# Router weights made stationary in a graph network's node update: four transposed tiles stream past them at a time

## The edit

In the node update the operands of the router product change places. The eight weight columns become stationary, and the transposed tiles are gathered four at a time in one buffer of 512 columns and stream past them. This gives logits with the experts on the partitions, [8 x 512], which ScalarE copies to SBUF and TensorE turns back, tile by tile, with small matmuls against an 8x8 identity. VectorE then reads four tiles' logits in one operation. The 49th tile goes alone. The transposed tiles, the logits and the turned logits each use one buffer (index 0) only.

```diff
--- before.py
+++ after.py
@@ -880,16 +880,18 @@
         std = sb("std", [P, 2, 1])
         row = sb("row", [P, 4, XROW])
         xn = sb("xn", [P, 2, D])
-        xT = sb("xT", [P, 2, D])
+        xT = sb("xT", [P, 2, KC, 4 * P])
+        rT = sb("rT", [NX, 2, 4 * P])
         ps_t = [ps(f"t{i}", [P, D]) for i in range(2)]
-        ps_r = [ps(f"r{i}", [P, NX]) for i in range(2)]
+        ps_r = [ps(f"r{i}", [NX, 4 * P]) for i in range(2)]
+        ps_q = [ps(f"q{i}", [P, 4, NX]) for i in range(2)]
         weights_in = sem("weights_in")
         tile_in = [sem(f"tile_in{i}") for i in range(4)]
         row_out = [sem(f"row_out{i}") for i in range(4)]
         den_ready, averaged = sem("den_ready"), sem("averaged")
         added, moments, std_ready, xn_ready = sem("added"), sem("moments"), sem("std_ready"), sem("xn_ready")
-        transposed, copied, routed, routes_read, ordered = (sem("transposed"), sem("copied"), sem("routed"),
-                                                            sem("routes_read"), sem("ordered"))
+        transposed, copied, routed, routes_copied = sem("transposed"), sem("copied"), sem("routed"), sem("routes_copied")
+        routes_turned, routes_read, ordered = sem("routes_turned"), sem("routes_read"), sem("ordered")
         exists = below(NT)
         block = ctx.enter_context(nc.Block())
 
@@ -963,9 +965,11 @@
                 dve.tensor_scalar(xn[:, s], row[:, r, 0:D], row[:, r, D:D + 1], row[:, r, D + 1:XROW],
                                   ALU.subtract, ALU.mult).then_inc(xn_ready, 1)
 
-            def keep_routes(i, s):
-                dve.wait_ge(routed, i + 1)
-                dve.tensor_tensor(c.route[:, bass.ds(i * NX, NX)], ps_r[s][:, :], brb[:, :], ALU.add).then_inc(routes_read, 1)
+            def keep_routes(k, s, n=4):
+
+                dve.wait_ge(routes_turned, k + 1)
+                dve.tensor_tensor(c.route[:, bass.ds(k * 4 * NX, n * NX)].rearrange("p (t e) -> p t e", e=NX), ps_q[s][:, 0:n],
+                                  brb[:, :].unsqueeze(1).broadcast_to([P, n, NX]), ALU.add).then_inc(routes_read, 1)
 
             denominator(0, 0, 0)
             denominator(1, 1, 0)
@@ -981,11 +985,12 @@
                     normalise(i + 1, (r + 1) % 4)
                 if exists(i + 2):
                     find_moments(i + 2, (r + 2) % 4)
-                if not isinstance(i, int) or i > 0:
-                    keep_routes(i - 1, (r + 1) % 2)
+                if r == 2 and (not isinstance(k, int) or k > 0):
+                    keep_routes(k - 1, 0)
 
             tiles(dve, link, NT, 4, step)
-            keep_routes(NT - 1, (NT - 1) % 2)
+            keep_routes(NT // 4 - 1, 0)
+            keep_routes(NT // 4, 0, 1)
 
         @block.scalar
         def _(act):
@@ -993,22 +998,31 @@
                 act.wait_ge(moments, i + 1)
                 act.activation(std[:, r % 2], row[:, r, D + 1:XROW], ACT.Sqrt, bias=c.eps[:, 0:1]).then_inc(std_ready, 1)
 
-            def copy(i, s):
+            def copy(i, r, k):
+
                 act.wait_ge(transposed, i + 1)
-                wait(act, routed, i - 1)
-                act.copy(xT[:, s], ps_t[s][:, :]).then_inc(copied, 1)
+                wait(act, routed, k)
+                act.copy(xT[:, 0, :, r * P:(r + 1) * P], ps_t[r % 2][:, :].rearrange("p (k n) -> p k n", k=KC)).then_inc(copied, 1)
+
+            def copy_routes(k, n=4):
+                act.wait_ge(routed, k + 1)
+                wait(act, routes_turned, k)
+                act.copy(rT[:, 0, 0:n * P], ps_r[0][:, 0:n * P]).then_inc(routes_copied, 1)
 
             root(0, 0)
             root(1, 1)
-            copy(0, 0)
+            copy(0, 0, 0)
 
             def step(i, r, k):
                 if exists(i + 2):
                     root(i + 2, (r + 2) % 4)
                 if exists(i + 1):
-                    copy(i + 1, (r + 1) % 2)
+                    copy(i + 1, (r + 1) % 4, k + (r + 1) // 4)
+                if r == 3:
+                    copy_routes(k)
 
             tiles(act, None, NT, 4, step)
+            copy_routes(NT // 4, 1)
 
         @block.tensor
         def _(pe):
@@ -1019,22 +1033,36 @@
                     ins = pe.transpose(ps_t[s][:, k * P:(k + 1) * P], xn[:, s, k * P:(k + 1) * P], c.ident[:, :])
                 ins.then_inc(transposed, 1)
 
-            def route(i, s):
-                pe.wait_ge(copied, i + 1)
-                wait(pe, routes_read, i - 1)
-                for k in range(KC):
-                    ins = pe.matmul(ps_r[s][:, :], xT[:, s, k * P:(k + 1) * P], wr[:, k], start=k == 0, stop=k == KC - 1)
+            def route(k, n=4):
+
+                pe.wait_ge(copied, 4 * k + n)
+                wait(pe, routes_copied, k)
+                for c4 in range(KC):
+                    ins = pe.matmul(ps_r[0][:, 0:n * P], wr[:, c4], xT[:, 0, c4, 0:n * P], start=c4 == 0, stop=c4 == KC - 1)
                 ins.then_inc(routed, 1)
+
+            def turn_routes(k, n=4):
+                pe.wait_ge(routes_copied, k + 1)
+                wait(pe, routes_read, k)
+                for t in range(n):
+                    ins = pe.matmul(ps_q[0][:, t], rT[:, 0, t * P:(t + 1) * P], c.ident[0:NX, 0:NX], start=True, stop=True)
+                ins.then_inc(routes_turned, 1)
 
             pe.wait_ge(weights_in, 32)
             transpose(0, 0)
 
             def step(i, r, k):
+                if r == 3:
+                    route(k)
                 if exists(i + 1):
                     transpose(i + 1, (r + 1) % 2)
-                route(i, r % 2)
+                if r == 1 and (not isinstance(k, int) or k > 0):
+                    turn_routes(k - 1)
 
             tiles(pe, None, NT, 4, step)
+            turn_routes(NT // 4 - 1)
+            route(NT // 4, 1)
+            turn_routes(NT // 4, 1)
 
 
 def route_phase(nc, c, f, W1, b1, W2, b2):
```

## What the kernel has to compute

```python
x = x + _L0_gnn_ref(_layernorm(x), src, dst, ...)     # (6250, 512)
...
xf = _layernorm(x)                                     # in the expert layer
router_logits = xf @ Wr + br                           # Wr is 512 x 8
topk_logits, topk_idx = jax.lax.top_k(router_logits, 1)
```

## The kernel as it stood

| | |
|---|---|
| median of 3 runs | 1880.2 us (1876.04 to 1881.46) |
| the profiled execution's own time | 1880.1 us |
| its span in the trace | 1878.3 us |
| TensorE (matmul / weight load) busy | 82% / 67% |
| VectorE busy | 66% |
| GpSimd busy | 57% |
| ScalarE busy | 32% |
| router matmuls (L1026) | 392 records, first at 1436.3 us, last at 1575.5 us |

### One profiled run, no edit

One profiled execution on the slowest core, in us unless ns is written; L12 is line 12 of the kernel. 1 busy time (PEld: TensorE's weight loads), 2 busy tenths in 40 slices (PEclk: granted clock), 3 DMA queues, 4 the chain that ended last, 5 costly groups with the idle time before them and its releaser, 6 DMA issues. The chain is left out here.

```text
span 1878.3 us, 41647 instructions
## 1 busy us (share of the span) xinstructions
PE 1548.3 (82%) x9493; PEld 1252.8 (67%) x9494; DVE 1241.8 (66%) x3355; ACT 610.4 (32%) x2088; POOL 1076.6 (57%) x1206
## 2 busy tenths in 40 slices
PE   1999956887979797888979788888786995599996
PEld 0788835775868676677767676767665885366664
DVE  5566645776768676766867676767565997655553
ACT  0111133443434343344444343344332331022221
POOL 3000007777777777777767676767645884444442
PEclk9999977999989898989989898999896555699998
DMA  5344407777777777878778676878666997433331
GB/s 147 114 129 133 135 34 211 215 216 223 221 222 221 222 228 224 230 207 228 225 217 227 193 220 186 227 209 228 190 150 188 274 276 252 145 126 122 120 118 46
DMA packets 129151, 352.14 MB, mean 187 GB/s; under 512 B 21729, under 2 KB 25827, under 8 KB 128445
## 3 DMA queue, kind: packets, MB, share of 16 engines
q0 software_dynamic: 76608, 252.16, 47.9%
q1 hardware_dynamic: 52124, 94.87, 15.6%
HBM read 295.15 MB, written 54.47 MB: 186 GB/s over the span
## 5 line engine op out<-in xcount | busy, mean ns | idle before, releaser
L625 POOL DMA_INDIRECT msg_rows<-node_table,msg_index x840 | 797.3, 949 | 239.7 <-issue 227.1
L805 PE MATMUL msg_ps_sum<-msg_message,msg_hot 128*128 128x260 f32 x3328 | 839.0, 406 | 77.8 <-issue 56.7
L805 PEld LDWEIGHTS msg_ps_sum<-msg_message,msg_hot 128*128 128x128 f32 x3328 | 645.5, 200 | 204.2 <-issue 106.0
L665 DVE TENSOR_TENSOR msg_message<-msg_rows,msg_ps_chain 128x2048 f32<-128x2048 f32 x208 | 473.8, 2278 | 2.2 <-issue 2.0
L664 DVE TENSOR_SCALAR msg_message<-msg_ps_chain 128x32 f32<-128x32 f32 x208 | 39.9, 192 | 258.4 <-PE msg_ps_sum L805 225.2
L266 PE MATMUL nod_ps_v<-proj,nod_xT 128*128 128x264 f32 x784 | 183.7, 388 | 0.0
L706 ACT COPY msg_hotT<-msg_ps_chain 128x512 bf16<-128x512 bf16 x212 | 124.0, 585 | 152.1 <-PE msg_ps_chain L781 123.1
L713 ACT COPY msg_stage<-logit 128x48 bf16 x848 | 161.4, 232 | 21.5 <-issue 7.8
L647 DVE TENSOR_SCALAR msg_hot<-msg_lane,step_dst 128x128 bf16<-128x128 bf16 x856 | 163.8, 268 | 2.6 <-issue 2.5
L266 PEld LDWEIGHTS nod_ps_v<-proj,nod_xT 128*128 128x128 f32 x784 | 146.2, 191 | 22.8
L790 PEld LDWEIGHTS msg_ps_chain<-msg_stage,msg_hotT 128*128 128x128 bf16 x2544 | 92.0, 96 | 85.0 <-ACT msg_hotT L706 48.3
(11 more groups left out here) (184 smaller groups left out, 1537.7 us busy)
## 6 DMA issues: line engine op xcount, KB each, us to landing
msg_rows<-node_table,msg_index POOLq DMA_INDIRECT x840, 4.2
node_table<-nod_row SPq DMA_DIRECT2D x49, 260.0 KB, 2.1
sums<-msg_out SPq DMA_DIRECT2D x49, 260.0 KB
upd_agg<-sums SPq DMA_DIRECT2D x49, 260.0 KB, 3.6
x_rows<-upd_row SPq DMA_DIRECT2D x49, 257.0 KB, 4.0
nod_xt<-in_x SPq DMA_DIRECT2D x48, 256.0 KB, 2.7
upd_xt<-in_x SPq DMA_DIRECT2D x48, 256.0 KB, 4.5
w<-in_L_ffn_W SPq DMA_DIRECT2D x16, 512.0 KB, 10.4
```

The lines of the kernel that those rows point to most:

```text
L625: pool.indirect_dma_start(out=rows[:, r, j], out_offset=None, in_=table, in_offset=bass.IndirectOffsetOnAxis(ap=index[:, r, j:j + 1], axis ...
L665: dve.tensor_tensor(message[:, b, :, 0:D].rearrange("p g (h f) -> p g h f", h=H), rows[:, q, :, 0:D].rearrange("p g (h f) -> p g h f", h=H ...
L805: ins = pe.matmul(ps_sum[:, half * BANK:][:, bass.ds(at, SUM // 2)], hot[:, q, j], message[:, q % 2, j, half * (SUM // 2):(half + 1) * (SU ...
```

## Forecast, written ahead of the run

VectorE was taken to set the pace, with a new closed loop making it wait: (4.8 + 6 - 7.3 - 0.75) x 12 = +33 us, less a little on VectorE, giving 1910 us, range 1882 to 1938.

## On the chip

Slower: a run takes 1.3% more time than it did.

| | before | after |
|---|---|---|
| median (4 runs each) | 1878.1 us | 1902.2 us (1895.6 to 1907.0) |
| ratio, 95% interval | | 1.0126 (1.0087 to 1.0165) |
| profiled execution / its span | 1880.1 / 1878.3 us | 1899.9 / 1898.1 us |
| VectorE's first to last normalisation in the node update | 1432.3 to 1569.9: 137.6 us | 1430.2 to 1587.0: 156.8 us |
| last normalisation to the routing phase's first read of the logits | 6.8 us | 10.5 us |

A forecast was written before the change was run, and what follows sets the result against it.

The forecast's parts named there:

- The removed routing matmuls: TensorE in the node update: routing, 1.71 us a tile, runs behind VectorE's next tile, so removing it frees nothing on the path.
- A closed loop: Node update: routing waits for the fourth tile's copy; next transposes, ScalarE's copies and the root for VectorE queue behind it.
- The burst: TensorE's routing R of four tiles, eight passes of 512 columns: 3.8 to 7.3 us, taken as about 6.
- the wait: VectorE's delay in each of 12 groups: new path of 4.8 us plus R, beyond the 7.3 us there.
- fixed steps: Path besides routing: two transpose sets (1.1 each), two copies (0.59), logits copy (0.6), root, reciprocal and handovers (0.8): 4.8 us.
- room: VectorE's time from one normalisation's end to the start of the third after it: 3 x 2.86 - 1.3 = 7.3 us.
- What comes back: About 0.75 us a waiting group: a normalisation without GpSimd beside it takes 0.55 us instead of 1.34.
- the engine that sets the pace: VectorE where the change acts: busy 37.07 of 40 us, eight operations and 2.86 us a tile.
- 36 saved reads: VectorE's 49 reads of logits replaced by 13: about 4 to 5 us saved, estimated from short operations.
- The other side, 1876 us: Node update: denser streaming keeps the clock full, R is 3.8 us, nothing waits, saved reads show; faster given 0.13.

## Afterwards

### Why the prediction was right about the slowdown, and where it was off

The prediction was 1910 us, slower, in 1882 to 1938; measured were 1902.2 us against 1878.1, that is 24 us instead of 30 more.

The main cause: the order of the instructions on two engines, not the amount of work. TensorE now routes four tiles in one uninterrupted burst of eight matmul passes, 4.7 to 6.6 us long. The next transposes stand behind it; on ScalarE the copy of these transposes, and the copy of the logits, stand ahead of the square root that VectorE needs for the tile after next. VectorE waits 27.2 us in all for that root, up to 3.1 us behind a burst, where it waited 0.6 us before. With the root moved ahead of the two copies and nothing else changed, the kernel took 1884.3 us instead of 1902.2; with the burst also parted, so that the transposes run in its middle, it took 1880.4 us against 1878.6 for the kernel before, and the loop over the tiles was as long as before the change (137.0 against 137.6 us). A second buffer for the transposed tiles, with the orders kept, left it at 1901.8 us. With a burst of a quarter of the length, three quarters of the logits' sum being left out, the waits were gone too (0.4 us) and the kernel took 1880.1 us. So order and length make the loss together.

Point by point:

- The removed routing matmuls were said to lie off the path. This holds: TensorE's matmuls are busy 9.87 us in a group of four tiles, where 36.53 us for 14 tiles made 10.4, and nothing came of it.
- A closed loop was forecast from the order of the program: TensorE's burst, then the next transposes, their copy and the logits' copy on ScalarE, and only then the root that VectorE needs. It came so. The Trainium skill, page "TensorE: Matmul & The Clock Gate", section "Architectural detail: the array is 16× 32×32, not 1× 128×128", says that ScalarE and VectorE take their instructions strictly in order. The trace agrees: the variance was ready at 1565.05 us, and the root began at 1568.34, behind the two copies ahead of it, which began at 1567.39 and 1567.87.
- The burst was taken as about 6 us, between 3.8 at the full clock and 7.3 at the lower level. The twelve bursts took 4.71, 5.49, 5.96 and so on up to 6.56 us, and the last 4.92, 6.1 on average.
- The term that was mis-sized is the wait. It was forecast as 4.8 us of fixed steps plus 6 us of burst minus 7.3 us of room, 3.5 us a group or 42 us in all; it was 27.2 us, 0.73 to 3.10 us behind each of ten bursts. Behind the eleventh VectorE waited for the last load, and behind the twelfth only the 49th tile is left. In a late group the fixed steps took 10.54 - 6.55 = 4.0 us (from the end of one normalisation to the start of the third after it, less the burst), not 4.8: the transposes ran at the full clock on both sides of the burst, 0.66 instead of 1.11 us for a tile. In the early groups the burst itself was shorter.
- What comes back was forecast as 0.75 us a group, 9 us; the normalisations became 9.9 us shorter.
- VectorE was taken as the engine that sets the pace, so that its 36 saved reads would give 4 to 5 us. That step failed. With 13 reads instead of 49 and the waits gone (by a quarter of the burst, or by the root moved and the burst parted) the loop took 137.5 and 137.0 us, against 137.6; four tiles in its middle took 11.4 us in both instead of 11.5. In three of four tiles the rows show a ring of GpSimd's two operations and a handover from VectorE instead, 2.8 us long, in the kernel before as well: VectorE's operation on the denominators ends 0.02 to 0.04 us after GpSimd's addition, although it begins 0.2 to 0.4 us before that addition ends. The Trainium skill, page "SBUF — State Buffer", section "SBUF: two separate sides", says that VectorE in its two-port modes and GpSimd share a pair of ports by an exclusive lock, so that the later one blocks. That fits these rows in outline, with a VectorE operation on 8 columns lasting 0.13 to 0.49 us in the changed kernel; no run separated it, so this cause of the ring is argued and not shown.
- The tail was left out of the sum. The last group's logits must be copied, turned and read after the last normalisation, and the 49th tile goes through the same once more: 10.5 us instead of 6.8. The best of these kernels still pays it, with 11.0 us.
- The other side, 1876 us, wanted the clock to stay full through the stage. It did not: in a late group the clock was granted full from about 1566 to 1573 us, with the end of the burst and the light work behind it, and 0.50 again when the next burst began.
- That 24 us came so near to the forecast 30 is in part luck. The wait was put 15 us too high; against that stand some 3 us for saved reads that hardly came, 3.7 us of tail and 1.5 us of a later last load, which the sum did not have.

### What to carry to other kernels

When several small matmuls are gathered into one long burst, look for what stands behind the burst in each engine's program, and whether a short operation that another engine needs stands behind a wait for it; moving one square root gave back 18 of 24 us. An engine that is 93% busy need not set the pace (VectorE did in one tile of four): check what is inside its operations' durations, by what else ends with them, before counting time taken off it as a gain. And count the tail once per change: batching adds the whole chain of the last batch at the end.

### What the runs showed of the hardware

The clock came late for the work that wanted it. In a late group it was 0.50 through 1560 to 1566 us, while 512 columns a pass streamed without a gap (1.06 us a pass at the median of the group's eight, 0.62 at the shortest), and full in the microseconds behind, with TensorE busy 0.27 of one of them. The first burst of the stage was over in 4.71 us and the eleventh took 6.56, none of these shorter than the one before (the twelfth, at the end of the loop, took 4.92), so less and less of a burst ran at the full clock. So the share of a stretch at the full clock (0.75 on average here, where it was 0.50 before) says little of what the dense part of it gets.
